# Two attention layers on one core: third stack rows behind the casts, token transposes ahead of the row-maximum transposes, second-layer key blocks and channel tokens built at other places

## The diff under test

The third segment's copies become a step of their own, `third_rows`: in the start section's first half they all follow the third cast, in its second half each tile's copies are put behind the handover or a `project1` cast. On TensorE, `tokens` goes ahead of `shift0` in the loop. `blocks1` is split in `keys1` and `tokens1`: in the start section both stand where `blocks1` stood; in the loop `keys1` waits until DVE has read the last `rec` bank of the first layer's first half and `tokens1` until TensorE has written the last `cexp` bank, both inside the turn before the use. Their inputs `KT1` and `TOK` get their own load step and semaphore.

```diff
- ("project0", 0, 0, 2), ("values0_of", 0),
+ ("project0", 0, 0, 2), *(("third_rows", 0, 0, t) for t in range(3)), ("values0_of", 0),
...
- ("load1", 0), ("blocks1", 0), ("split1", 0, 0), ("project0", 0, 1, 0), ("project0", 0, 1, 1),
- ("project0", 0, 1, 2), ("handover", 0, 0), ("weights_ready",), ("project1", 0, 0, 0), ("maxima0", 0, 1, 0),
- ("project1", 0, 0, 1), ("maxima0", 0, 1, 1), ("project1", 0, 0, 2), ("maxima0", 0, 1, 2),
+ ("load_keys1", 0), ("load1", 0), ("keys1", 0), ("tokens1", 0), ("split1", 0, 0), ("project0", 0, 1, 0), ("project0", 0, 1, 1),
+ ("project0", 0, 1, 2), ("third_rows", 0, 1, 0), ("handover", 0, 0), ("weights_ready",), ("project1", 0, 0, 0), ("maxima0", 0, 1, 0),
+ ("project1", 0, 0, 1), ("third_rows", 0, 1, 1), ("maxima0", 0, 1, 1), ("project1", 0, 0, 2), ("third_rows", 0, 1, 2), ("maxima0", 0, 1, 2),
... # loop; the first number is how many batches ahead
- ("shift0", 1, 0), ("normalize1", 0, 1),
+ ("shift0", 1, 0), ("load_keys1", 1), ("normalize1", 0, 1),
...
- ("split0", 1, 1), ("attend0", 1, 0, 4), ("channel_shift", 0),
+ ("split0", 1, 1), ("keys1", 1), ("tokens1", 1), ("attend0", 1, 0, 4), ("channel_shift", 0),
...
- ("maxima0", 1, 1, 3), ("shift0", 1, 1),
-           ("tokens", 0), ("tokens_back", 0),
+ ("maxima0", 1, 1, 3), ("tokens", 0), ("shift0", 1, 1),
+           ("tokens_back", 0),
...
- ("attend0", 1, 1, 4), ("blocks1", 1), ("reciprocals0", 1, 1),
+ ("attend0", 1, 1, 4), ("reciprocals0", 1, 1),
... # SyncE
+ def load_keys1(b):
+     if not isinstance(b, int):
+         sp.wait_ge(blocks1_ready, b * 7)
+     sp.dma_start(KT1[:], keys_of(b, 1)).then_inc(keys1_here, 16)
+     sp.dma_start(TOK[:], scratch("TOK", b)).then_inc(keys1_here, 16)
... # GpSimd
+ def keys1(b):
+     pool.wait_ge(keys1_here, b * 32 + 32)
+     if isinstance(b, int):
+         pool.wait_ge(here["second"], here_all["second"])
+     else:
+         R1.wait_full(pool, b - 1, "sT", 1, PAIRS1 - 1)
+         R0.wait_read(pool, b, "rec", 0, 2)
+     tiles1 = (slice(0, 4), slice(4, 8), slice(8, 10))
+     for i, (dst, x, y) in enumerate(key_blocks(KB1H, KT1[:, 0], mKB1, tiles1)
+                                     + key_blocks(KB1L, KT1[:, 1], mKB1, tiles1)):
+         nc.gpsimd.tensor_tensor(dst, x, y, ALU.mult).then_inc(blocks1_ready, 1)
+         pool.wait_ge(blocks1_ready, b * 7 + (i + 1))
+ def tokens1(b):
+     if not isinstance(b, int):
+         R1.wait_full(pool, b - 1, "cexp", 1)
+     nc.gpsimd.tensor_tensor(CAS[0:3 * HT]..., TOK..., mCAS..., ALU.mult).then_inc(blocks1_ready, 1)
+     pool.wait_ge(blocks1_ready, b * 7 + 7)
... # ScalarE
- if isinstance(b, int):
-     act.wait_ge(q0_hi, (b * 2 + s) * 3 + (t + 1))
-     for j, p in enumerate(pairs_of(t)):
-         act.dma_start(QS0[SEG[2], p]..., q0H[32 * j:32 * j + 32, t]...).then_inc(third_here, 16)
+ def third_rows(b, s, t):
+     act.wait_ge(q0_hi, (b * 2 + s) * 3 + (t + 1))
+     for j, p in enumerate(pairs_of(t)):
+         act.dma_start(QS0[SEG[2], p]..., q0H[32 * j:32 * j + 32, t]...).then_inc(third_here, 16)
```

More of the change, by code:

```diff
@@ L182 @@
          ("blocks0", 0),
[1 row of a table removed]
+         ("project0", 0, 0, 0), ("project0", 0, 0, 1), ("project0", 0, 0, 2), *(("third_rows", 0, 0, t) for t in range(3)), ("values0_of", 0),
          ("tables", 0), ("split_weights", 0, "Wo0"), ("maxima0", 0, 0, 0), ("split0", 0, 1), ("keys", 1), ("maxima0", 0, 0, 1),
@@ L215 @@
           ("channel_maxima", 0, 8), ("channel_maxima", 0, 9), ("attend0", 1, 0, 3), ("channel_maxima", 0, 10),
-          ("channel_maxima", 0, 11), ("split0", 1, 1), ("attend0", 1, 0, 4), ("channel_shift", 0),
+          ("channel_maxima", 0, 11), ("split0", 1, 1), ("keys1", 1), ("tokens1", 1), ("attend0", 1, 0, 4), ("channel_shift", 0),
           ("reciprocals0", 1, 0), ("attend0", 1, 0, 5), ("rec_split0", 1, 0), ("attend0", 1, 0, 6), ("normalize0", 1, 0),
@@ L222 @@
           ("channel_values", 0, 9), ("maxima0", 1, 1, 1), ("channel_values", 0, 10),
-          ("channel_values", 0, 11), ("maxima0", 1, 1, 2), ("channel_end", 0), ("maxima0", 1, 1, 3), ("shift0", 1, 1),
-          ("tokens", 0), ("tokens_back", 0),
+          ("channel_values", 0, 11), ("maxima0", 1, 1, 2), ("channel_end", 0), ("maxima0", 1, 1, 3), ("tokens", 0), ("shift0", 1, 1),
+          ("tokens_back", 0),
           ("token_scores", 0), ("token_softmax", 0), ("attend0", 1, 1, 0),
@@ L386, in layers @@
         mask_ready, shift_ready = sem("mask_ready"), sem("shift_ready")
-        pack0_here, pack1_here, blocks0_ready, blocks1_ready = (
-            sem(k) for k in ("pack0_here", "pack1_here", "blocks0_ready", "blocks1_ready"))
+        pack0_here, pack1_here, keys1_here, blocks0_ready, blocks1_ready = (
+            sem(k) for k in ("pack0_here", "pack1_here", "keys1_here", "blocks0_ready", "blocks1_ready"))
         x_hi, x_lo, q0_hi = sem("x_hi"), sem("x_lo"), sem("q0_hi")
@@ L531, in context_done @@
                 sp.wait_ge(stored, STORES)
+            def load_keys1(b):
[3 more added lines that the diff above has]
+                sp.dma_start(TOK[:], scratch("TOK", b)).then_inc(keys1_here, 16)
             def load1(b):
                 R1.wait_before(sp, b, 0)
-                sp.dma_start(KT1[:], keys_of(b, 1)).then_inc(pack1_here, 16)
-                sp.dma_start(TOK[:], scratch("TOK", b)).then_inc(pack1_here, 16)
                 sp.dma_start(V1[:], scratch("V1", b)).then_inc(pack1_here, 16)
@@ L561, in _ @@
             run(sp, {"load_first": load_first, "store_keys": store_keys, "load0": load0, "project0": project0, "shift0": shift0,
-                      "store_context": store_context, "context_done": context_done, "load1": load1,
+                      "store_context": store_context, "context_done": context_done, "load_keys1": load_keys1, "load1": load1,
                       "project1": project1, "channel_shift": channel_shift, "final": final})
@@ L589, in load_x @@
                     .then_inc(x_here[s], 16)
[L591 to L597, removed]
             def key_blocks(dst, src, mask, tiles):
@@ L625, in blocks0 @@
                 pool.wait_ge(blocks0_ready, b * 4 + 4)
-            def blocks1(b):
-                pool.wait_ge(pack1_here, b * 80 + 80)
-                if isinstance(b, int) and b == 0:
+            def keys1(b):
+                pool.wait_ge(keys1_here, b * 32 + 32)
+                if isinstance(b, int):
                     pool.wait_ge(here["second"], here_all["second"])
+                else:
+                    R1.wait_full(pool, b - 1, "sT", 1, PAIRS1 - 1)
+                    R0.wait_read(pool, b, "rec", 0, 2)
                 tiles1 = (slice(0, 4), slice(4, 8), slice(8, 10))
[L633 to L637, removed]
+                for i, (dst, x, y) in enumerate(key_blocks(KB1H, KT1[:, 0], mKB1, tiles1)
[5 more added lines that the diff above has]
+                    R1.wait_full(pool, b - 1, "cexp", 1)
+                nc.gpsimd.tensor_tensor(CAS[0:3 * HT].rearrange("p (h c) -> p h c", h=H1),
+                                        TOK[:].unsqueeze(1).to_broadcast([3 * HT, H1, C]),
+                                        mCAS[:].unsqueeze(2).to_broadcast([3 * HT, H1, C]), ALU.mult)\
+                    .then_inc(blocks1_ready, 1)
+                pool.wait_ge(blocks1_ready, b * 7 + 7)
             def split0(b, s):
@@ L647, in split0 @@
                 pool.wait_ge(x_lo, b * 4 + (2 * s + 2))
-            run(pool, {"clear": clear, "split_weights": split_weights, "context_done": context_done, "load_x": load_x, "blocks0": blocks0, "blocks1": blocks1, "split0": split0})
+            run(pool, {"clear": clear, "split_weights": split_weights, "context_done": context_done, "load_x": load_x, "blocks0": blocks0, "keys1": keys1, "tokens1": tokens1, "split0": split0})
         @block.scalar
@@ L699, in project0 @@
                 nc.scalar.copy(q0H[:, t], R0.bank("q", s, t)[:]).then_inc(q0_hi, 1)
-                if isinstance(b, int):
-                    act.wait_ge(q0_hi, (b * 2 + s) * 3 + (t + 1))
-                    for j, p in enumerate(pairs_of(t)):
-                        act.dma_start(QS0[SEG[2], p].bitcast(F32), q0H[32 * j:32 * j + 32, t].bitcast(F32))\
-                            .then_inc(third_here, 16)
+            def third_rows(b, s, t):
+                act.wait_ge(q0_hi, (b * 2 + s) * 3 + (t + 1))
+                for j, p in enumerate(pairs_of(t)):
+                    act.dma_start(QS0[SEG[2], p].bitcast(F32), q0H[32 * j:32 * j + 32, t].bitcast(F32))\
+                        .then_inc(third_here, 16)
             def shift0(b, s):
@@ L840, in _ @@
             run(act, {"split_query": split_query, "split_weights": split_weights, "tables": tables, "tokens_split": tokens_split,
-                      "context_done": context_done, "handover": handover, "split0": split0, "split1": split1, "project0": project0, "shift0": shift0,
```

(3 more changed lines are left out.)

## The computation

```python
def layer0(h, ctx):                     # 20 heads of 16
    q, k, v = h @ Wq, ctx @ Wk, ctx @ Wv
    p = softmax(q @ k.T / sqrt(16))     # per head
    return (p @ v) @ Wo + bo + h

def layer1(h, ctx):                     # 8 heads of 40
    enc, ca = ctx[:, :60], ctx[:, 60:]  # 60 keys, 4 tokens
    hs = mha(h @ Wq, enc @ Wk, enc @ Wv)
    ca_q1 = einsum('btc,th->bch', ca, Wq_ca)[:, indices]   # channels are the queries
    ca_hs1 = mha(ca_q1, h, h)
    ca_hs2 = mha(ca_hs1 @ Wq, ca @ Wk_ca, ca @ Wv_ca)
    return (hs + ca_hs2) @ Wout + b_out + h
```

## Where the time went without the edit

| what | value |
|---|---|
| time, median of 3 runs (lowest, highest) | 711.8 us (709.99, 715.89) |
| the profiled execution's own time | 718.69 us |
| its span | 717.0 us |
| mean granted TensorE clock | 0.942 |
| TensorE matmul busy (PE) | 631.1 us, 88% |
| VectorE busy (DVE) | 361.9 us, 50% |
| ScalarE busy (ACT) | 294.1 us, 41% |
| GpSimd busy (POOL) | 91.2 us, 13% |
| chain that ended last | PE 64%, DVE 15%, ACT 7%, issue 7%, DMA 3% |
| a copy of third stack rows issued by ACT (L704), 20 of them | median 612 ns |
| one `recL` operation on DVE (L978), 64 of them | mean 436 ns |

### Profiler output for the unedited kernel

One profiled execution on the slowest core, in us unless ns is written; L12 is line 12 of the kernel. 1 busy time (PEld: TensorE's weight loads), 2 busy tenths in 40 slices (PEclk: granted clock), 3 DMA queues, 4 the chain that ended last, 5 costly groups with the idle time before them and its releaser, 6 DMA issues.

```text
span 717.0 us, 10647 instructions
## 1 busy us (share of the span) xinstructions
PE 631.1 (88%) x3670; PEld 421.9 (59%) x3670; DVE 361.9 (50%) x657; ACT 294.1 (41%) x587; POOL 91.2 (13%) x78
## 2 busy tenths in 40 slices
PE   4898879899999898989999888989999888899795
PEld 2765656675557565665557555666547556565462
DVE  4556351756763436446663446446573446366503
ACT  2324235443354354532454445442454444433171
POOL 4241400040020003040020003032020003000000
PEclk9979888999999989999979989999999989999996
DMA  8946450025101341015100342014100331000002
GB/s 262 269 103 208 114 126 1 1 51 143 21 2 27 87 135 57 15 30 141 31 1 14 98 119 75 0 42 133 43 1 8 99 113 40 1 12 1 0 1 73
DMA packets 35278, 48.41 MB, mean 68 GB/s; under 512 B 13139, under 2 KB 17667, under 8 KB 35232
## 3 DMA queue, kind: packets, MB, share of 16 engines
q1 hardware_dynamic: 33024, 41.72, 21.5%
q0 software_dynamic: 1248, 4.72, 2.2%
q10 hardware_dynamic: 960, 1.31, 0.8%
HBM read 17.85 MB, written 9.60 MB: 38 GB/s over the span
## 4 chain that ended last, share of the span: by engine, by line
PE 64%; DVE 15%; ACT 7%; issue 7%; DMA 3%; ACTq 1%; SPq 1%; POOL 1%; DVEq 0%; POOLq 0%
PE bank L1181 45%; PE bank L1397 6%; DVE cmax L1059 4%; PE bank L1265 3%; DVE nmax L955 3%; PE bank L1125 2%; ACT recH L734 2%; DVE nmax L1027 1%; DMA X_sb<-in_xT 1%; ACTq L704 1%; PE bank L1224 1%; PE bank L1312 1%; DMA QS<-nmaxT 1%; PE bank L1441 1%; PE bank L1325 1%
## 5 line engine op out<-in xcount | busy, mean ns | idle before, releaser
L815 ACT ACTIVATE PO<-bank 128x384 f32<-128x384 f32 x128 | 54.1, 500 | 35.1 <-PE bank L1181 34.7
L726 ACT ACTIVATE loaded_P<-bank 128x512 f32<-128x512 f32 x80 | 43.0, 599 | 53.8 <-PE bank L1181 53.5
L1059 DVE TENSOR_REDUCE cmax<-bank 128x1 f32<-128x512 f32 x96 | 59.7, 678 | 7.9 <-PE bank L1181 7.7
L955 DVE TENSOR_REDUCE nmax<-bank 128x8 f32<-128x512 f32 x64 | 40.6, 682 | 28.7 <-PE bank L1181 28.6
L642 POOL TENSOR_TENSOR XL<-X_sb,XH 128x1024 fp32r<-128x1024 f32 x8 | 18.9, 2357 | 261.0 <-ACT XH L692 261.0
L1397 PE MATMUL bank<-PO,X1N_sb 128*64 128x192 f32 x512 | 52.0, 335 | 0.0
L1181 PE MATMUL bank<-GS_sb,CAS_sb 96*128 96x512 f32 x96 | 43.0, 488 | 7.0 <-DVE cmax L1059 3.7
L1397 PEld LDWEIGHTS bank<-PO,X1N_sb 128*64 128x64 f32 x512 | 32.6, 136 | 14.3 <-issue 9.4
L1007 DVE SCALAR_TENSOR_TENSOR X_sb<-bank,bo_sb,X_sb 128x512 f32<-128x512 f32 x24 | 18.0, 750 | 45.3 <-PE bank L1181 45.2
L1181 PE MATMUL bank<-CAS_sb,GS_sb 97*128 97x384 f32 x128 | 36.6, 375 | 2.2 <-ACT PO L815 1.8
L1019 DVE TENSOR_TENSOR q1L<-bank,q1H 128x512 fp32r<-128x512 f32 x24 | 16.6, 691 | 41.5 <-ACT q1H L767 41.5
(11 more groups left out here) (172 smaller groups left out, 1303.2 us busy)
## 6 DMA issues: line engine op xcount, KB each, us to landing
QS<-q0H SPq DMA_DIRECT2D x156, 64.0 KB, 2.0
X_sb<-in_xT POOLq DMA_DIRECT2D x6, 768.0 KB, 6.1
QS<-q0L SPq DMA_DIRECT2D x64, 64.0 KB, 2.0
out_T<-x1T SPq DMA_DIRECT2D x8, 512.0 KB, 3.0
X_sb<-in_xT SPq DMA_DIRECT2D x2, 768.0 KB, 9.1
QS<-q0H ACTq DMA_DIRECT2D x20, 64.0 KB, 4.9
QS<-nmaxT SPq DMA_DIRECT2D x8, 160.0 KB
scratch_V<-early_V SPq DMA_DIRECT2D x1, 1280.0 KB, 6.8
```

Of the source, the lines that this page charges most:

```text
L726: R0.read(nc.scalar.activation(P0[:, i], R0.bank("sT", s, i)[:], ACT.Exp, scale=SCALE0), "sT", s, i)
L815: R1.read(nc.scalar.activation(PCA[:, n % CSLOTS], R1.bank("csT", p, kt)[:, 0:PC], ACT.Exp, scale=SCALE1), "csT", p, kt)
L955: R0.read(nc.vector.tensor_reduce(nmax0[:, qt, 8 * t:8 * t + 8], R0.bank("max", s, qt, t)[:].rearrange("p (h k) -> p h k", k=NK), axis=AX. ...
L1059: R1.read(nc.vector.tensor_reduce(cmax2[:, m, s:s + 1], R1.bank("cmax", m, s)[:], axis=AX.X, op=ALU.max), "cmax", m, s)
```

## Timing with the edit

Run time went down by 1.5%.

The changed kernel took 701.96 us (median of 4 runs, 697.14 to 704.4) against 712.07 us for the kernel before; the ratio is 0.9851, 95% interval 0.9809 to 0.9893. That is 10.1 us less. The profiled execution took 704.4 us.

The account below looks back on a forecast made before the run. TensorE, busy 88% of the span with 64% of the chain of waits, was taken as the bound, so only shortening its waits counts. 3.3 + 1.5 + 3.3 - 1.0 = 7.1 us, from 711.8 to 704.7; predicted 705 us, range 701 to 710.5.

Parts of the forecast that it names:

- The product beside recL: Each turn: tokens' product on GpSimd moved away from DVE's four recL operations, 1.1 us a turn, 3.3 us in all.
- the product would do no harm there: Product's new place: it meets DVE operations that read PSUM, which were taken not to stall.
- The loss at the key blocks' new place: Behind the rec reads, key blocks meet the output split's SBUF-only subtractions: about 0.3 us a turn back, 1 us in all.
- The third rows behind the casts: Start section: ACT's copies behind the casts cut TensorE's first wait by about 2.5 us, the second wholly; 3.3 us.
- The token transposes ahead: Each turn: 1.1 us of transposes fit the last maximum's wait; shift's ACT and DMA path leaves 0.5 us, 1.5 in all.
- The other side: Key products stall DVE most of 3.6 us a turn, shift arrives later: 714 us; slower by over 1% given 0.05.

## Afterwards

### Why the prediction was right

The kernel is 10.1 us faster where 7.1 us were forecast (701.96 us against 705 us, inside the range of 701 to 710.5, but only 1 us from its lower end), and the largest part of it, about half, comes by a mechanism that was named. The main cause is that GpSimd's multiplication of the channel tokens no longer runs beside DVE's four recL operations: holding that product there again, with all else as changed, brought TensorE's wait for recL back from 0.2 to 4.8 us and took back 2.0 us of the time by the medians and 3.6 us by the ratios to the kernel before (0.9921, 0.9874 to 0.9967, and 0.987, 0.9813 to 0.9927). The wait shows it; the times point the same way without being clear of zero.

**The product beside recL: right, undersized.** It was forecast at 1.1 us a turn, 3.3 us in all, by taking four operations at the mean of 436 ns, 1.74 us, as their undisturbed length. That mean was drawn from all 64 operations of the kernel before and so held the stalled ones; it also adds lengths of operations that overlap. Undisturbed, the four take 1.22 us. Behind the product they took 2.28 to 3.65 us in the six turns of two traces of the kernel before, and the one turn that the forecast read, with 2.76 us and a wait of 1.35 us, was a mild one: in the same trace TensorE waited 1.22 and 2.24 us in the other two. So the wait fell by 4.8 us over three turns, 1.6 us a turn, and recL's sum from 24.6 to 19.2 us. Moving the key blocks and the tokens' product alone gave 4.6 us (ratio 0.9935, 0.9905 to 0.9965). The undisturbed value stood in the same trace: in the first layer's first half of the first turn, where GpSimd was idle, the kernel before has the four operations at 1.23 us.

The stall is a block and not a slowdown. In the kernel before, the first recL operation alone took 1.97 us from 272.95 us, to 274.92 us, and the GpSimd product ended at 272.03 + 2.75 = 274.78 us; the other three took their usual 0.34 us each. So what a turn loses is the rest of the product that is left when recL starts: with a start 0.92 us into the product the four took 2.76 us, with 1.06 us 2.63 us, with 0.03 us 3.65 us. The Trainium skill, page "SBUF — State Buffer", section "SBUF: two separate sides", states that DVE and GpSimd share a port pair as an exclusive lock, held for the whole instruction, and that on DVE's side an operation with two SBUF inputs takes it against a GpSimd operation that reads SBUF. The traces agree: recL, with two SBUF inputs, waits for the product's end, and where a recL operation was first by 0.06 us, the product was the longer one (2.90 us instead of 2.75 us). They also agree on the other side of that rule: the x1T additions, which read one input from PSUM, took 1.88 us for three both beside the moved product and in the kernel before without it. The forecast that the product would do no harm there was right.

**The loss at the key blocks' new place: wrong.** It was forecast at 0.3 us a turn, 1 us in all. The stall on DVE is there: the subtractions q0L, which now run beside the key blocks, rose from 684 to 776 ns in the mean and q0H from 690 to 802 ns, and the three of a turn took 0.8 us longer. TensorE lost nothing by it: it had channel work meanwhile, and from the first recL product to the first product with the split output it needed 6.76 us before and 6.75 us after. The step that failed is from DVE's stall to TensorE's time: the stage was not asked what TensorE does meanwhile.

**The third rows behind the casts: right in the trace.** 3.3 us were forecast. The wait for the query casts fell from 6.0 to 2.3 us, and 0.9 us of it came back as a wait for maxima, since four of ACT's copies now stand ahead of its cast q1H and so of DVE's q1L and the maxima behind it. That is 2.8 us. Over two traces of the kernel before the two waits together were 9.2 and 11.0 us, over four of the changed program 6.4 to 8.1 us, in the mean 2.7 us less. Timed alone the part gave 1.3 us, with an interval of 3.8 us less to 1.2 us more, so its worth in time isn't shown more closely.

**The token transposes ahead: about right in size, for a wrong reason.** 0.5 us a turn were forecast, since the shift's path through ACT and DMA was taken to hold the rest. Timed alone the part gave 1.4 us, with an interval of 3.6 us less to 0.8 us more. In its trace the stage was 0.8, 0.5 and 0.8 us shorter in the three turns, 2.1 us in all. The DMA of the shift held nothing: it was issued no earlier, as the forecast said, and yet the product that was taken to wait for it came 0.8 us sooner. The forecast had read the releaser of a weight load, 0.96 us for that DMA, while the product of that load had waited for ACT's exponential (0.55 us). What took most of the win is another wait, which wasn't foreseen: of 0.9 us won ahead of the maxima's transposes and 0.6 us behind them, 1.0 us went to ACT's copy of the transposed tokens, which queues behind the two copies of the shift. That the size came out near is luck.

**The other side** was a time of 714 us from key products that stall DVE where TensorE waits for it, and from a shift that arrives later behind the tokens. The stall came, 1.5 us over all 16 q0L and 0.9 us over all 8 q0H operations, and TensorE didn't wait for it. The shift's DMA was issued 3.59 us behind the last maxima product before and 3.60 us after, so it wasn't later.

**What the sum leaves.** The three parts timed alone give 1.3 + 1.4 + 4.6 = 7.3 us, the whole 10.1 us, or by three further measurements of the changed program ratios of 0.9847, 0.9870 and 0.9882, that is 8.4 to 10.9 us. Each of these numbers is uncertain by 2 to 3 us either way, so they agree, and whether the parts help one another stays open. By TensorE's waits the three give 2.7 + 2.1 + 4.8 = 9.6 us. Its idle time fell by 9.7 us in the mean over two traces before and four after, of which 1.3 us are waits at the loop's returns that don't belong to the change. The two first traces differ by more, 717.0 - 702.3 = 14.7 us, and 2.7 us of it are such waits. The forecast of 7.1 us was too low because the recL term was 1.5 us too small and the loss at the key blocks, 1 us, didn't come.

### What to carry to other kernels

Before moving GpSimd work, list which DVE operations run beside it and ask of each whether both inputs are in SBUF; beside operations that read PSUM the same work was free here, and where DVE did stall, beside a stage in which TensorE had other work, TensorE lost nothing. Take an operation's undisturbed length from a place in the trace where the suspected neighbour is idle, never from the mean of a group that holds the disturbed ones, and look at the disturbed ones in every turn: what a block costs depends on when it is met. Before a wait is put down to a DMA, read the row of the product as well as that of its weight load, and ask whether the product follows the DMA's issue at a fixed distance. An engine's step moves in time only when its waits or its neighbours in its own order change, so read from the trace where it ran before judging what a move did.

### What was not expected of the hardware

At the loop's two returns TensorE stood either not at all or 1.2 to 1.5 us in "issue", in one and the same program: the kernel before had it 2 of 2 times in its first trace and 1 of 2 in its second, the four traces of the changed program 2 of 8 times, the third rows alone 0 of 2, the token transposes alone 2 of 2, the moved blocks alone 1 of 2. The count of instruction loads on queue q8 follows it without an exception in these nine traces: 33 with no such wait, 34 with one, 35 with two. Thus in the changed kernel's second trace, first TensorE's waits from 290 to 312 us, around the first return, then the queue's row of the page:

```profile
PE bank L1192 <- issue: 1.2, 1, 1.2
```

```profile
q8 instruction: 34, 0.56, 0.4%
```

With the product held beside recL the page has 35 loads, and TensorE stood only 0.3 us at each return, so an extra load doesn't cost the same each time. That q8 serves TensorE is inferred from this count. The Trainium skill, page "Runtime: NRT & Kernel Launch", section "Instruction fetch mechanics", states that a taken branch whose target isn't in the loaded window forces a fetch before execution goes on. The traces agree that loads stand at the returns: around the first one, the loads of q8 start at 304.0, 304.2 and 308.9 us in the first trace of the kernel before, which has the wait, and at 294.9 and 298.7 us in that of the changed one, which hasn't, while away from the returns they are some 14 to 35 us apart in these traces. Why one more load is sometimes made there no run here settles. It means that up to 3 us between two single traces of this kernel may be chance.

The granted clock moves single traces as well: with the third rows alone it was 0.951 on average and TensorE's busy time 621.4 us, in the kernel before 0.942 and 631.1 us, for the same 3670 matmuls. So two single traces are better compared by their waits than by their spans, and the waits too differ somewhat from trace to trace.
